# Reordered tile steps in attention, ternary weights made by two engines, and the first feed-forward group taken into the attention pipeline

## The edit

- Order on TensorE in each half: scores, P's transposes, q, o's projection, values (before: scores, o, P, q, values). ScalarE's and VectorE's orders follow: ScalarE writes o's branch last and scales x one half later; VectorE takes the statistics behind the splits.
- SyncE issues the transposes of o ahead of those of x in a pair; tiles 3 and 4 of x are loaded in the block before.
- Ternary weights in two passes: GpSimd compares below the threshold into a two-chunk buffer, VectorE compares above and subtracts in one operation.
- o's low half is made by GpSimd as a plain difference; o is scaled through the ones column beside the values (1.0, not W_SCALE), so that the multiplication by W_SCALE is gone.
- The sums for the two thresholds and the thresholds are made half a pair (one tile) later.
- The first feed-forward group's x goes through the same path as attention's x (statistics, ScalarE, GpSimd, DMA transposes), as pairs 16 and 17; its four transposes on TensorE and the splits behind them are gone. Two of its first products (`first_up`) are put among the last tiles, the column sums ahead of its third product, and the table for Gelu is loaded at the end of attention.

```diff
 # weights: GpSimd, then VectorE
-g.tensor_scalar(wt[:, c, :], wc[c % 2][:], thr[:, 0, w:w + 1], None, ALU.is_gt)
-g.tensor_scalar(wb[:], wc[c % 2][:], thr[:, 1, w:w + 1], None, ALU.is_lt).then_inc(w_cmp, 1)
-g.tensor_tensor(wt[:, c, :], wt[:, c, :], wb[:], ALU.subtract).then_inc(w_done, 1)
+g.tensor_scalar(wb[:, c % 2], wc[c % 2][:], thr[:, 1, w:w + 1], None, ALU.is_lt).then_inc(w_cmp, 1)
+v.scalar_tensor_tensor(wt[:, c, :], wc[c % 2][:], thr[:, 0, w:w + 1], wb[:, c % 2],
+                       ALU.is_gt, ALU.subtract).then_inc(w_done, 1)
 # o's low half
-v.scalar_tensor_tensor(oh[:, s, 1], o[:, s], W_SCALE, oh[:, s, 0], ALU.mult, ALU.subtract).then_inc(oh_lo, 1)
+g.tensor_tensor(oh[:, n % 2, 1], o[:, n % 2], oh[:, n % 2, 0], ALU.subtract).then_inc(oh_lo, 1)
 # SyncE, pair i
-if i + 2 < NP: turn_x(i + 2, 0)
 if i:          turn_o(2 * i - 2)
-if i + 2 < NP: turn_x(i + 2, 1)
+turn_x(i + 2, 0)
...
-if i:          turn_o(2 * i - 1)
+if i:          turn_o(2 * i - 1)
+turn_x(i + 2, 1)
 # TensorE, half of tile n
 scores(i, s, par, sc_ps)
-project_o(n - 3, 1 - s, pair=i - 2 + s)
 transpose_p(n - 1, 1 - s)
 project_q(i + 1, s, 1 - par, Q, turned=(known >= 2))
+project_o(n - 3, 1 - s, pair=i - 2 + s)
 weigh_v(n - 1, 1 - s)
 # VectorE, half of tile n
 shift_scores(n, s)
-o_low(n - 2, s)
-stats(i + 1, s)
 p_low(n - 1, 1 - s)
 q_low(i + 1, s, 1 - par, Q)
+stats(i + 1, s)
+for c in chunks_of(n - 1): ternarize(c)
 norm_o(n - 1, 1 - s)
 # GpSimd, half of tile n
+o_low(n - 2); rstd(i + AHEAD) if s; x_low(i + 2, s); add_branch(n - 4)
+for c in chunks_of(n): weights_below(c)
 # TensorE, end of attention
 transpose_o(NL - 1, 0, O)
-transpose_group(2)
-transpose_group(3)
+first_up(0)
 weigh_v(NL, 1)
 project_o(NL - 1, 0, products=(0,))
 transpose_o(NL, 1, OT_LAST)
 project_o(NL - 1, 0, products=(1, 2))
+first_up(1)
 project_o(NL, 1, to=O_LAST)
```

More of the change, by code:

```diff
@@ L122, in build @@
         pieces, fseq = sem("f_pieces_made"), sem("f_dve_seq")
-        gseq, g_ve_ready, g_rs_ready, g_xn_ready, g_xt_prod, g_xt_hi, g_xt_ready = (sem("f_" + n) for n in (
-            "ln_seq", "ve_ready", "rs_ready", "xn_ready", "xt_product", "xt_hi", "xt_ready"))
+        gseq, g_ve_ready, g_rs_ready, g_xn_ready, z_prod = (sem("f_" + n) for n in (
+            "ln_seq", "ve_ready", "rs_ready", "xn_ready", "z_product"))
+        Z_BANKS = (6, 0)
         def norm_x(i, for_pool=False):
@@ L153, in norm_group @@
             last.then_inc(gseq, 1)
-            nc.vector.wait_ge(gseq, 2 * g + 1)
+            nc.vector.wait_ge(gseq, 2 * g - 1)
             nc.vector.memset(pad[:], 0.0)
@@ L158, in norm_group @@
             last.then_inc(gseq, 1)
-            nc.vector.wait_ge(gseq, 2 * g + 2)
+            nc.vector.wait_ge(gseq, 2 * g)
             nc.vector.tensor_scalar(g_ve[:], g_mv[:, :, 1], LN_EPS, X_SCALE ** -2, ALU.add, ALU.mult).then_inc(g_ve_ready, 1)
         def scale_group(g, tiles=range(GT)):
-            nc.vector.wait_ge(g_rs_ready, g + 1)
+            nc.vector.wait_ge(g_rs_ready, g)
             for tt in tiles:
@@ L178, in build @@
             vd = sb(att, "vd", [P, 2, 2, NJ, 3 * VW], f16)
-            lent = g_xt[:].rearrange("p a k n -> p (a k n)").rearrange("p (b a k n) -> p b a k n", b=2, a=2, k=DB)
-            xts = (lent[:, 0], sb(att, "xt", [P, 2, DB, 2 * P], f16)[:])
-            qs = (lent[:, 1], sb(att, "q", [P, 2, DB, 2 * P], f16)[:])
+            lent_x = g_xt[:, 0].rearrange("p k n -> p (k n)").rearrange("p (a k n) -> p a k n", a=2, k=DB)
+            lent_q = g_xn[:, 0:2].rearrange("p t n -> p (t n)").bitcast(f16).rearrange("p (a k n) -> p a k n", a=2, k=DB)
+            oh = g_xn[:, 2:4].rearrange("p t n -> p (t n)").bitcast(f16).rearrange("p (s a n) -> p s a n", s=2, a=2)
+            xts = (lent_x, sb(att, "xt", [P, 2, DB, 2 * P], f16)[:])
+            qs = (lent_q, sb(att, "q", [P, 2, DB, 2 * P], f16)[:])
             axh = sb(att, "axh", [P, 2, 2, D], f16)
@@ L185, in build @@
             osc = sb(att, "osc", [P, 1])
-            psum = att.enter_context(nc.psum_tensor("psum", [P, 8 * 512], f32))
+            psum = keep.enter_context(nc.psum_tensor("psum", [P, 8 * 512], f32))
             sc_ps = psum[:, 0:3 * 512]
@@ L270, in scale_x_on_act @@
                 nc.scalar.wait_ge(ax_turned[s], 16 * i - 32)
-                tile = xs[:, ds(i, 1), s, :].rearrange("p a n -> p (a n)")
-                nc.scalar.activation(xn[:, s, :], tile, ACT.Identity, bias=shift[:, s:s + 1], scale=rs[:, s:s + 1])
+                again = isinstance(i, int) and i >= NP
+                tile = xs[:, ds(i - NP if again else i, 1), s, :].rearrange("p a n -> p (a n)")
+                full = nc.scalar.activation(xn[:, s, :], tile, ACT.Identity, bias=shift[:, s:s + 1], scale=rs[:, s:s + 1])
+                if again:
+                    full.then_inc(g_xn_ready, 1)
                 nc.scalar.activation(axh[:, s, 0, :], tile, ACT.Identity, bias=shift[:, s:s + 1],
@@ L333, in _ @@
                         sp.dma_start(xs[:, 2], x_v[:, 2]).then_inc(x_in, 16)
+                        for i in (3, 4):
+                            sp.wait_ge(x_in, 16 * i - 32)
+                            sp.dma_start(xs[:, i], x_v[:, i]).then_inc(x_in, 16)
                     @block.gpsimd
@@ L581, in build, with chunks_of @@
                 asum = sb(run, "asum", [P, 8])
+                gelu_pad = sb(run, "gelu_pad", [P, 1])
                 asum2 = sb(run, "asum2", [P, 2])
                 PW = 4
-                wb = sb(run, "wb", [P, CW], f16)
+                wb = sb(run, "wb", [P, 2, CW], f16)
                 branch = sb(run, "branch", [P, 2, D])
-                CHUNKS = (0, 0, 1, 1, 1, 2, 1, 1, 1, 2, 1, 1, 1, 2, 1, 0)
+                CHUNKS = (0, 0, 0, 1, 2, 1, 1, 2, 1, 1, 2, 1, 1, 2, 1, 0)
+                def chunks_of(n):
+                    chunks = range(sum(CHUNKS[0:n // 2]), sum(CHUNKS[0:n // 2 + 1]))
+                    return chunks[n % 2:n % 2 + 1]
                 PT_BLOCKS = ((0, 4), (4, 8), (8, NJ))
@@ L632, in turn_x @@
                             sp.wait_ge(ax_lo, 2 * (i - 2) + s + 1)
-                            sp.wait_ge(q_prod, 2 * i - 2)
-                            sp.dma_start_transpose(xts[i % 2][:, :, :, s * P:(s + 1) * P].rearrange("p a k n -> p (a k) n"),
+                            if i < NP:
+                                sp.wait_ge(q_prod, 2 * i - 2)
+                                to = xts[i % 2][:, :, :, s * P:(s + 1) * P]
+                            else:
+                                sp.wait_ge(q_prod, 2 * NP)
+                                to = g_xt[:, :, :, (2 * (i - NP) + s) * P:(2 * (i - NP) + s + 1) * P]
+                            sp.dma_start_transpose(to.rearrange("p a k n -> p (a k) n"),
                                                    axh[:, s].rearrange("p a n -> p (a n)")).then_inc(ax_turned[s], 16)
+                        load_sum(0)
+                        load_chunk(0)
+                        load_chunk(1)
                         def turn_o(n):
@@ L686, in rstd, with x_low, o_low @@
                             g.tensor_tensor(shift[:], less_mean[:], rs[:], ALU.mult).then_inc(shift_ready, 1)
[L688 to L691, removed]
+                        def x_low(i, s):
+                            pool.wait_ge(ax_hi, 2 * i - 4 + s + 1)
+                            g.tensor_tensor(axh[:, s, 1, :], xn[:, s, :], axh[:, s, 0, :], ALU.subtract).then_inc(ax_lo, 1)
+                        def o_low(n):
+                            pool.wait_ge(oh_hi, n + 1)
+                            g.tensor_tensor(oh[:, n % 2, 1], o[:, n % 2], oh[:, n % 2, 0], ALU.subtract).then_inc(oh_lo, 1)
                         def add_branch(n):
@@ L698, in group_rstd, with weights_below @@
                         def group_rstd(n):
-                            pool.wait_ge(g_ve_ready, n + 1)
+                            pool.wait_ge(g_ve_ready, n)
                             g.tensor_tensor(g_rs[:], g_ve[:], neg_half[:, 0:GT], ALU.pow).then_inc(g_rs_ready, 1)
-                        def ternarize(c):
+                        def weights_below(c):
                             w = c // 8
                             pool.wait_ge(w_in[c % 2], 16 * (c // 2) + 16)
-                            g.tensor_scalar(wt[:, c, :], wc[c % 2][:], thr[:, 0, w:w + 1], None, ALU.is_gt)
-                            if c:
-                                pool.wait_ge(w_done, c)
-                            g.tensor_scalar(wb[:], wc[c % 2][:], thr[:, 1, w:w + 1], None, ALU.is_lt).then_inc(w_cmp, 1)
-                            pool.wait_ge(w_cmp, c + 1)
-                            g.tensor_tensor(wt[:, c, :], wt[:, c, :], wb[:], ALU.subtract).then_inc(w_done, 1)
+                            if c % 8 == 0:
+                                pool.wait_ge(thr_made, w + 1)
+                            if c >= 2:
+                                pool.wait_ge(w_done, c - 1)
```

(120 more changed lines are left out.)

53 lines of the change are left out of this document (9 added, 44 removed).

## The computation

```python
# attention: queries from the normalised x, keys and values from the context
q, k, v = split_heads(layernorm(x) @ w_q.T), split_heads(ctx @ w_k.T), split_heads(ctx @ w_v.T)
attn = softmax(q @ k.T * HEAD_DIM ** -0.5)
x = x + tanh(g_xattn) * (merge_heads(attn @ v) @ w_o.T)

# feed-forward: both weights are ternary, sign(W) where |W| > gamma/2, else 0
gamma(W) = mean(abs(W)) + 1e-6
h = layernorm(gelu(layernorm(x) @ ternary(W_fc).T)) * ln_w + ln_b
x = x + tanh(g_ffn) * (h @ ternary(W_proj).T)
```

## Where the time went without the edit

| | |
|---|---|
| time, median of 3 runs | 816.39 us (815.96 to 817.64) |
| the profiled execution: its own time, its span | 818.86 us, 817.1 us |
| TensorE matmul busy | 768.7 us, 94% of the span, 5626 instructions |
| VectorE busy | 659.1 us, 81% |
| ScalarE busy | 465.4 us, 57% |
| GpSimd busy | 308.4 us, 38% |
| mean granted TensorE clock | 0.981 of full speed |

### Its profile

One profiled execution on the slowest core, in us unless ns is written; L12 is line 12 of the kernel. 1 busy time (PEld: TensorE's weight loads), 2 busy tenths in 40 slices (PEclk: granted clock), 3 DMA queues, 4 the chain that ended last, 5 costly groups with the idle time before them and its releaser, 6 DMA issues.

```text
span 817.1 us, 15083 instructions
## 1 busy us (share of the span) xinstructions
PE 768.7 (94%) x5626; PEld 442.8 (54%) x5626; DVE 659.1 (81%) x1154; ACT 465.4 (57%) x751; POOL 308.4 (38%) x247
## 2 busy tenths in 40 slices
PE   4878899989998999889999999999999999999996
PEld 4556666767776777644444444444444444444442
DVE  7668868878897889768959969879799699776765
ACT  2459776656655655445656555466466555654751
POOL 2342767969997996410303003003012030301100
PEclk9969999999999999999999999999999999999998
DMA  8079854464535533100100200201102003011011
GB/s 299 1 247 243 190 162 103 92 130 116 127 95 127 116 79 67 26 1 1 40 13 20 78 8 27 78 0 52 53 0 77 26 19 84 0 51 51 1 39 65
DMA packets 108277, 61.33 MB, mean 75 GB/s; under 512 B 93376, under 2 KB 93888, under 8 KB 108224
## 3 DMA queue, kind: packets, MB, share of 16 engines
q1 hardware_dynamic: 108224, 60.65, 28.7%
HBM read 29.69 MB, written 8.39 MB: 47 GB/s over the span
## 4 chain that ended last, share of the span: by engine, by line
issue 49%; POOL 6%; DVE 0%; POOLq 0%
POOL xs L1211 6%; DVE t L1399 0%; POOL grs L1220 0%; POOLq L1161 0%; POOLq L1211 0%; DVE t L1423 0%; POOL g_rs L1204 0%; POOL t L1199 0%; POOLq L1222 0%; POOLq L1209 0%; POOL t L1194 0%; DVE gr L1403 0%; POOLq L1219 0%; POOL t L1197 0%; POOLq L612 0%
## 5 line engine op out<-in xcount | busy, mean ns | idle before, releaser
L1247 PE MATMUL R<-wt,gw 128*128 128x512 f16 x1024 | 236.7, 379 | 0.0
L1317 ACT ACTIVATE gf<-Z 128x512 f32<-128x512 f32 x128 | 75.6, 590 | 177.6 <-PE Z L1236 177.6
L1247 PEld LDWEIGHTS R<-wt,gw 128*128 128x128 f16 x1024 | 99.5, 98 | 119.5 <-issue 0.8
L1361 DVE SCALAR_TENSOR_TENSOR gw<-gf,wsc,gw 128x512 f16<-128x512 f32 x128 | 103.0, 805 | 51.1 <-ACT gw L1323 51.1
L1236 PE MATMUL Z<-g_xt,wt 128*128 128x512 f16 x512 | 117.9, 379 | 1.1 <-PEq L612 1.1
L1236 PE MATMUL Z<-g_xt_odd,wt 128*128 128x512 f16 x512 | 117.7, 379 | 0.0
L806 PE MATMUL psum<-wo,ot 128*128 128x512 f16 x384 | 91.5, 389 | 7.9 <-DMA ot<-oh 7.8
L1220 POOL TENSOR_TENSOR grs<-ge,neg_half 128x4 f32<-128x4 f32 x8 | 8.1, 1012 | 238.4 <-DVE ge L1395 238.4
L1323 ACT ACTIVATE gw<-gf,wsc 128x512 f16<-128x512 f32 x128 | 92.4, 722 | 4.4
L1236 PEld LDWEIGHTS Z<-g_xt,wt 128*128 128x128 f16 x512 | 49.9, 98 | 62.0 <-issue 2.0
L1369 DVE TENSOR_TENSOR s<-s,gf 128x512 f32<-128x512 f32 x112 | 83.0, 741 | 0.0
(11 more groups left out here) (168 smaller groups left out, 1196.2 us busy)
## 6 DMA issues: line engine op xcount, KB each, us to landing
xs<-x SPq DMA_DIRECT2D x16, 512.0 KB, 5.2
wt<-w_ffn SPq DMA_DIRECT2D x8, 1024.0 KB, 5.9
wc<-w_ffn SPq DMA_DIRECT2D x16, 512.0 KB, 4.9
out<-ob SPq DMA_DIRECT2D x28, 256.0 KB, 2.1
wt<-wk_t SPq DMA_DIRECT2D x1, 1024.0 KB, 6.2
wt<-wq_t SPq DMA_DIRECT2D x1, 1024.0 KB, 8.5
wt<-wv_t SPq DMA_DIRECT2D x1, 1024.0 KB, 11.4
wt<-wo_t SPq DMA_DIRECT2D x1, 1024.0 KB, 13.3
```

Of the source, the lines that this page charges most:

```text
L1247: last = mm(R[tt][:, :], gw[:, a, h, tt * P:(tt + 1) * P], wpr[:, h, :], start=(h == 0 and a == 0), stop=(h == HB - 1 and a == 1))
L1317: a_.activation(gf[:, h % GR], Z[h % NZ][:, :], ACT.Gelu, scale=1.0 / X_SCALE).then_inc(gelu_done, 1)
L1361: v.scalar_tensor_tensor(gw[:, 1, h, :], gf[:, h % GR], wsc[:, h:h + 1], gw[:, 0, h, :], ALU.mult, ALU.subtract).then_inc(gw_ready, 1)
```

## Expected

The prediction took TensorE to bound the kernel throughout. Its terms, 816.4 - 15 (waits) + 2 (thresholds) - 2.2 (junction transposes), gave 801.2 us; it said 802 us, range 795 to 811.

## Timing with the edit

Run time went down by 1.1%.

The changed kernel takes 808.12 us (median of 4 runs, 807.22 to 809.63) against 817.01 us for the kernel before (4 runs): a ratio of 0.9888, with a 95% interval of 0.9859 to 0.9917. The gain is 8.9 us; 14.4 us were forecast, and the time lies inside the range of 795 to 811 us. The profiled execution took 807.22 us, with a span of 805.4 us.

A forecast was written before the change was run, and what follows sets the result against it.

The forecast's parts named there:

- The sum: Whole kernel: 816.4 us, less 15 and 2.2 us, plus 2 us, gives 801.2 us, stated as 802 us.
- 19.7 us of named waits: TensorE in attention, 60 to 345 us: waits for transposed o 7.8, P's low half 4.4, q's 4.5, threshold sums 3.0 us.
- 15 us of the 19.7 as removed: TensorE in attention: earlier transposes of o and the new product order were to remove 15 us of waiting.
- a load that stays below TensorE: VectorE, at 235.6 us, loses 32.1 us of o's low half, gains 22 us, and so stays less busy than TensorE.
- The thresholds: q's product in attention waits for them without o's product in between: 2 us back, twice at about 1 us.
- The end: Junction after attention: the first group's own transposes go, 2.2 us of TensorE; the remaining fill is only moved earlier.
- VectorE's chunk passes: VectorE gains one pass over 16 weight chunks, at twice 685 ns each: 22 us.
- o's low half on GpSimd: GpSimd gains about 38 us for this work, at 1247 ns each, and loses 80.4 us of chunk passes.
- The way to slower: VectorE's order becomes the limit: TensorE waits 0.8 us for normalisation in 28 turns, 22 us back, about 823 us; slower 0.07.

## Looking back

### Why the prediction held in its range, and where its sum failed

**The outcome in one line.** The change is worth about 18 us, and one load in a blocked queue takes 9.0 us of that back. With that load issued ahead of the transpose that blocked it, and nothing else altered, the changed kernel took 799.1 us; as changed it takes 808.1 us; the kernel before takes 817 us.

**The sum.** It came to 801.2 us, two us from what the kernel takes without the blocked load, and it had no term for that load. Both the hit and the nearness are partly luck. The loss of 9.0 us was unforeseen, and the range of 795 to 811 us was just wide enough for it. In the rest, errors cancel: with the load ahead all 19.7 us of named waits are gone where 15 were taken, 9.9 us of other waits stand in the list of 60 to 345 us where 2 were expected, and the start and the slow stretches behind waits (below) had no term. From the scores of tile 28 to those of tile 31 the changed kernel needs 32.4 us, the one with the load ahead 24.0 us: the loss is all there. The forecast looked at which result each product waits for, and did not go through SyncE's list for a new wait with old entries behind it. The new one is in the change: the turned x of the first feed-forward group goes into a buffer that is lent to attention, so it may only start after the last product of q, and the last weight chunk's load stands behind it. GpSimd then stood for 13.9 us, VectorE for 6.8 us, TensorE for 6.4 us, and TensorE's next instructions ran in part at 1.2 GHz (the granted clock averages 0.93 and 0.90 over 300 to 320 and 320 to 340 us).

**The step that failed: "15 us of the 19.7 as removed", by order.** The forecast gave each named wait of TensorE its length as a price, and its removal to the new orders. The named waits did go, but not by order alone, and their lengths are not their prices. With the transposes of o put first in the queue and nothing else changed, their wait fell from 7.8 to 2.4 us, the one for P's low half rose from 4.4 to 8.0 us, and the time stayed (ratio 1.0016, interval 0.9996 to 1.0035). TensorE's order alone gave 7.3 us (810.1 us). The work moved between GpSimd and VectorE alone, which the sum had booked only as a load that stays below TensorE, gave 9.1 us (808.3 us), and both together 13.7 us (804.2 us). In the middle of attention, from the scores of tile 8 to those of tile 28, the kernel before takes 188.9 us, with the order alone 185.2, with the work moved alone 180.9, with both 179.4 and as changed 181.5 us. So in that stretch, by one trace each, the moved work gives more than the order; over the whole kernel their intervals overlap (4.6 to 12.4 us and 5.8 to 10.5 us). It shortens the waits for two operands together: moved alone it took the wait for o from 7.8 to 3.5 us and the one for P from 4.4 to 2.3 us.

**What a wait costs.** The list of waits lacks a part. In the kernel before, waits of 1.5 and 2.1 us for the transposed o were each followed by a stretch at a granted clock of 1.2 GHz, in which o's product took 4.36 and 4.45 us instead of 2.75. TensorE's idle time from 60 to 345 us and the time lost by such slow instructions come to 23.2 us before (19.9 and 3.3), 21.9 with the queue's order alone (17.6 and 4.3), 15.7 with TensorE's order alone (14.1 and 1.6), 14.6 with the work moved alone and 9.8 with both (no slow stretch there). Against before that is 1.3, 7.5, 8.6 and 13.4 us less; the measured gains were none, 7.3, 9.1 and 13.7 us. So, counted afterwards in one trace each, idle and slow time do add up to the gain; what the list did not say beforehand is which waits an edit takes away, and which of them bring a slow stretch.

How the moved work does that is read from the traces, not settled by a run of its own. In the kernel before, GpSimd's three passes per chunk (2.90, 2.89 and 2.13 us) stand ahead of its other duties, and others wait for those. First, x's low halves come late; SyncE's transpose of x waits for them, and the transpose of o stands behind it (start us, us, engine, line, operation; in brackets the idle time before it and what ended it):

```profile
161.21 2.13 POOL L710 TENSOR_TENSOR wt<-wt,wb 128x1024 f16<-128x1024 f16 x1
...
162.05 1.85 DVE L1003 SCALAR_TENSOR_TENSOR oh<-o,oh 128x512 f16<-128x512 f32 x1
...
163.31 2.73 POOL L691 TENSOR_TENSOR axh<-xn,axh 128x512 f16<-128x512 f32 x2
...
164.94 1.24 SPq L634 DMA_TRANSPOSE g_xt<-axh  x1
...
166.29 1.40 SPq L643 DMA_TRANSPOSE ot<-oh  x1
...
170.66 4.45 PE L806 MATMUL psum<-wo,ot 128*128 128x512 f16 x12 [2.06 <-DMA ot<-oh]
```

SyncE's waits for x's low halves from 60 to 345 us add up to 46.4 us before and to 10.8 us with the work moved alone. Second, GpSimd's addition of o's branch comes late; ScalarE waits for it before it writes the next branch, and makes P's high half after that:

```profile
258.58 1.71 POOL L696 TENSOR_TENSOR xs<-xs,branch 128x512 f32<-128x512 f32 x1
...
260.38 0.69 ACT L908 ACTIVATE branch<-psum,osc 128x512 f32<-128x512 f32 x1 [5.45 <-POOL xs L696]
...
262.34 1.49 PE L781 MATMUL psum<-vd,pt 128*128 128x66 f16 x33 [1.23 <-DVE pt L988]
```

This is the longest wait for P's low half in the kernel before; VectorE had itself stood idle for 1.8 us by then, waiting for ScalarE. ScalarE's waits for that addition are 10.8 us in 3 turns before, and none with the work moved alone. Third, VectorE's low half of o, ahead of P's low half in its order, took 0.68 or 0.69 us in 15 of 30 turns; in the other 15 it began while a GpSimd operation was under way and took 0.79 to 2.07 us. That these longer turns delayed TensorE is not shown. The new chunk pass varies in the same way: 1.28 us where GpSimd stood idle, 2.16 us where it started together with a GpSimd subtraction of 1.16 us. The Trainium skill, "SBUF — State Buffer", section "SBUF: two separate sides", states that a VectorE operation with two inputs in SBUF and a GpSimd operation that reads SBUF share one pair of ports, and that the later of the two blocks for the whole of the other. The trace agrees for GpSimd's additions and subtractions: the slow chunk pass ends 1.07 us after the subtraction does, nearly the 1.28 us of a pass that stands alone, and the 12 low halves of o that began in one end 0.54 to 0.56 us after it. For GpSimd's compares it does not agree over their whole recorded length: the chunk pass that began at 293.69 us, 0.43 us into a compare of 2.86 us, took 1.76 us and ended 0.67 us before the compare did.

**What was missed on the other side: the start.** The forecast counted waits from 60 us on. By the scores of tile 8 the changed kernel is already 7.6 us ahead, 3.6 us more than the kernel before with order and moved work alone (4.0 us). No run times the start by itself; the traces show what differs. Before, VectorE took the statistics of tile 3 of x ahead of the first scores' maxima, and so waited for that tile's load, with TensorE waiting 2.7 us for the second scores, and the granted clock was at 1.2 GHz for about 3.4 us behind that wait; three lines of the timeline of before:

```profile
49.63 1.29 DVE L129 BATCH_NORM_STATS2 st<-xs 128x6 f32<-128x512 f32 x2 [3.60 <-DMA xs<-x]
...
51.12 1.47 DVE L978 TENSOR_REDUCE mxs<-psum 128x12 f32<-128x924 f32 x2
...
54.06 0.78 PE L234 MATMUL psum<-kd,g_xt 64*128 64x154 f16 x18 [2.68 <-DVE pr L982]
```

The change loads tiles 3 and 4 one block earlier and puts those statistics behind the first scores' maxima, and the order turns round, without either wait:

```profile
45.54 1.44 DVE L984 TENSOR_REDUCE mxs<-psum 128x12 f32<-128x924 f32 x2
...
48.30 1.28 DVE L127 BATCH_NORM_STATS2 st<-xs 128x6 f32<-128x512 f32 x2
...
50.91 0.82 PE L234 MATMUL psum<-kd,g_xn 64*128 64x154 f16 x18
```

**The smaller terms.** The thresholds were priced at 2 us and cost 3.4 us, twice 1.7. The end was priced at 2.2 us for the transposes that go; from the scores of tile 31 to the end the kernel is 4.0 us shorter (with the old end and the work moved it is 1.2 us shorter already), and the wait for the normalised o there fell from 1.0 to 0.2 us, with VectorE's two splits of the first group (1.28 us) no longer ahead of that normalisation. VectorE's chunk passes were put at 22 us and took 23.8; o's low half on GpSimd at 38 us and took 34.8. Those held.

**The way to slower.** It was said that the normalisation, behind the new chunk pass, could hold TensorE for 0.8 us in each of 28 turns. The place was right and the form was not: from 60 to 345 us it happened in 5 turns, once for 6.4 us because of the load, and four times for 3.6 us together.

### What to carry to other kernels

A list of waits on the bounding engine is not a list of gains: when one operand comes earlier, look at which operand of the same turn is due next, what delays them all together, and what the clock does behind each wait. Go through every in-order queue for a new wait and ask what stands behind it; here a load that had nothing to do with the transpose paid for it with 9 us, three engines further on. Where a part of a change frees two engines from each other, time it by itself before giving the gain to the order.

### What the runs showed that was not expected

One engine's idle stretch made its next work longer too: behind the 6.4 us of idle TensorE, P's transposes took 2.37 us and o's product 3.17 us, where the tiles before show 1.28 and 2.75 us, and the window's granted clock is 0.90 to 0.93. The blocked load cost 9.0 us of measured time, 2.6 us more than the wait that the trace names. The length of a wait does not tell by itself whether that follows: with TensorE's order alone, two waits of 1.72 us for the thresholds stand ahead of q's product, which took 2.78 us behind the first and, at a granted clock of 1.2 GHz, 4.39 us behind the second.
